# A graph layer on one core: where in a group the fetched tile's products and the edge products stand

## The chip, the cores and the metric

The kernel runs on one core of a Trainium2 chip. The metric is device time in microseconds (us) of one execution. Times from the trace come from one profiled execution; they count from the first instruction.

## The reference

N = 3125 nodes with D = 128 features, E = 50000 edges sorted by destination, R = 16 edge types, K = 8 node types.

```
h = maximum(layernorm(x), 0)
hW = einsum('nd,tdf->tnf', h, W_edge) + b_edge
msg = hW[etypes, src]; seg = dst * 16 + etypes
msg = msg / counts[seg]          # edges of that type into that node
agg = segment_sum(msg, dst)
hN = einsum('nd,tdf->tnf', h, W_node) + b_node
out = x + relu(hN[ntypes, arange(N)] + agg)
```

## The kernel before

The kernel sums the rows h of an edge's source first, by destination and edge type, into S (features x types x nodes), and applies the edge weights afterwards, for a block of 128 nodes at a time. There are 25 blocks.

The edges are cut into 391 tiles of 128, and two tiles make a pair, 196 in all. For each pair, GpSimd (POOL) gathers the 128 rows of a tile from `h_table` in HBM into a slot of G, one indirect DMA for each tile (L390); DVE builds one-hot matrices for the pair three ahead (`onehot`, L966); TensorE (PE) multiplies them (`sums`, L695, four products) into one of four PSUM banks; and DVE adds the bank into a window of S (`add`, L975). G has slots for 35 pairs. Before POOL gathers for a pair it waits until the gathers of the pair two before have landed (NEAR = 2).

Eight pairs make a group, and each group completes one block b. The pairs of a group are v = 0 to 7 in the code, so "pairs 2 to 4" in everyday counting are v1 to v3. The loop body is unrolled over 32 pairs, four groups; there are six bodies, 24 groups. In a group these steps stand between the pairs, in an order written out by hand on each engine:

- At v7 DVE multiplies the finished part of S by the reciprocal counts into Sn (`dve_scale`, L353, traced under the tile name union_a, the reciprocals as union_b). In the last pair of a body it first folds the ring's overhang back into S and clears it (L1021, L1025). ScalarE (ACT) then clears that part of S.
- PE forms the output of the block before in `out_ps`: the node part at v0 (`pe_out_node`, L328, L330), and the edge part in two halves (`pe_out_edge`, L337), 16 traced products each. DVE finishes the output from it (`dve_finish`, L360).
- The second tile of v7 is not gathered from HBM: DVE compares its source numbers with all node numbers (`dve_fetch`: a conversion, L262, then three mask parts over 9, 8 and 8 blocks, L267), PE multiplies the masks with `hh`, which holds all rows of h in SBUF (`pe_fetch`, L276, three parts of 9, 8 and 8 products), and ACT evicts the tile into G (`act_fetch`, L283). At v7 PE waits for it. So v7 has one gather and every other pair two.
- PE multiplies the nodes of the next block with its masks for the node types (`pe_node`, L317).
- The queue of SyncE (SP) has for each group: a load of the 64 KB source numbers (`src_row`, L255), a load of 1,024 KB reciprocal counts (L247) that waits until the scaling has released their buffer, and the store of an output block (L288), behind `dve_finish`, whose landing it waits for before it goes on.

Of the kernel before, what the change touches and what calls it, by code (L numbers as in the profile page):

```python
# [25 lines left out]
def gnn_layer(nc, x, src, dst, etype, ntype, w_edge, b_edge, w_node, b_node, out):  # L26
# [46 lines left out]
    with ctx:  # L73
# [185 lines left out]
        def dve_fetch(dve, b, p, use, part):  # L259
            if part == 0:  # L260
                dve.wait_ge(row_in[p], (use + 1) * 16)
                nc.vector.tensor_scalar(src_r16[:, p, :], src_row[:, p, :], float(-MID), None,  # L262
                                        ALU.add).then_inc(row_used, 1)
                dve.wait_ge(fetch_mm, b + 1)
                dve.wait_ge(row_used, b + 3)
            first, end = FETCH_PARTS[part]
            nc.vector.tensor_tensor(fetch[:, first:end, :],  # L267
                                    src_r16[:, p:p + 1, :].to_broadcast([P, end - first, P]),
                                    node_of[:, first:end, :], ALU.is_equal).then_inc(fetch_oh, 1)

        def pe_fetch(pe, b, part):
            pe.wait_ge(fetch_oh, 3 * b + part + 1)
            if part == 0:
                pe.wait_ge(fetched, b + 1)
            for k in range(*FETCH_PARTS[part]):
                last = nc.tensor.matmul(misc[:, 0:2 * D], fetch[:, k, :], hh[:, k, :],  # L276
                                        start=(k == 0), stop=(k == NB - 1))
            if part == 2:
                last.then_inc(fetch_mm, 1)
# [95 lines left out]
        def slot_of(pair):  # L375
            return (pair + BODY) % (BODY + LATE)
# [261 lines left out]
        def _(pe):  # L638
# [24 lines left out]
            with pe.If(bad < 1):  # L663
# [43 lines left out]
                def body(i, first):  # L707
                    for u in range(BODY):
                        if u % PPB == PPB - 1:
                            pe.wait_ge(fetched, 4 * i + u // PPB + 2)  # L710

                        added = u if first else LATE + i * PER + (u - 3 if u >= 4 else u - 5)
                        pair = i * BODY + LATE + u
                        sums(pair, (u + LATE) % 4, slot_of(pair), u % 4, added)
                        g, v = u // PPB, u % PPB
                        before = not (first and g == 0)
                        if v == 0 and before:
                            pe_out_node(pe, 4 * i + g - 1, (g - 1) % 2)
                        if v == 2 and before:
                            pe_out_edge(pe, 4 * i + g - 1, (g - 1) % 2, 0)  # L720
                        if v == 3 and before:
                            pe_out_edge(pe, 4 * i + g - 1, (g - 1) % 2, 1)
                        if v in (4, 5, 6):
                            pe_fetch(pe, 4 * i + g, v - 4)
                        if v == 6:
                            pe_node(pe, 4 * i + g + 1, (g + 1) % 2)
                body(0, True)
                for i in range(1, ITERS):
                    body(i, False)
# [40 lines left out]
        def _(dve):  # L770
# [156 lines left out]
            with dve.If(bad < 1):  # L927
# [74 lines left out]
                def body(i, first):  # L1002
                    n0 = LATE + i * PER
                    done = 0
                    for u in range(BODY):
                        pair = LATE + i * BODY + u
                        g, v = u // PPB, u % PPB
                        if u % 4 == 0:
                            at = windows(ring_i, LATE + i * BODY + u, 4, DVE)
                        ahead = pair + 3  # L1010

                        onehot((u + 3) % 4, seg[:, 2 * ahead:2 * ahead + 2])
                        if v in (1, 2, 3):
                            dve_fetch(dve, 4 * i + g, g % 2, 2 * i + g // 2, v - 1)
                        add(pair, (u + LATE) % 4, at[u % 4], n0 + done)
                        done += 1
                        if u == BODY - 1:

                            dve.wait_ge(zeroed, 4 * i + g + 1)
                            dve.wait_ge(s_add, n0 + done)  # L1020
                            nc.vector.tensor_tensor(S[:, :, 0:W], S[:, :, 0:W], S[:, :, RING:RING + W],  # L1021
                                                    ALU.add).then_inc(s_add, 1)
                            done += 1
                            dve.wait_ge(s_add, n0 + done)
                            nc.vector.memset(S[:, :, RING:RING + W], 0.0).then_inc(s_add, 1)  # L1025
                            done += 1
                        if v == PPB - 1:
                            dve.wait_ge(s_add, n0 + done)
                            dve_scale(dve, 4 * i + g, g % 2, g, 2 * i + g // 2)
                        if v == 5 and not (first and g == 0):  # L1030
                            dve_finish(dve, 4 * i + g - 1, (g - 1) % 2)
                    assert done == PER
                body(0, True)
# [83 lines left out]
```

## Time and profile before

| | us |
|---|---|
| three runs, median (lowest, highest) | 626.12 (618.73, 626.2) |
| the profiled execution | 624.48 |
| its span, first to last instruction | 622.6 |
| POOL busy | 403.1 (65%) |
| PE busy, matmuls | 432.1 (69%) |
| PE busy, weight loads | 351.4 (56%) |
| DVE busy | 365.7 (59%) |
| ACT busy | 172.6 (28%) |

The mean granted clock of TensorE is 0.91 of full speed. Matmuls are pipelined, so a busy PE is not a PE at its peak; and a share of busy time is a mean over stages. POOL's busy time counts a gather from its start to the end of its issue, not to its landing.

### The profile page before, as it was taken

What the parts mean: (1) busy time and instruction counts of PE and PEld (TensorE: products, weight loads), DVE (VectorE), ACT (ScalarE), POOL (GpSimd) and SP (SyncE); (2) the same over time, 40 slices, a digit from 0 to 9 for tenths busy, and PEclk for the clock granted to TensorE, in tenths of its full rate; (3) what the DMA queues carried; (4) which work ended last, traced back from release to release, by engine and by line L of the source; (5) the groups of instructions that cost most, each with busy time, mean ns of one, the idle gap of its engine ahead of it and who ended that gap; (6) DMA issues with size and microseconds to landing.
All of it is one profiled execution on the core that took longest, in us unless ns stands there. A gap on an engine that the chain in (4) does not pass through costs nothing.

```text
span 622.6 us, 9729 instructions
## 1 busy us (share of the span) xinstructions
PE 432.1 (69%) x3143; PEld 351.4 (56%) x3143; DVE 365.7 (59%) x913; ACT 172.6 (28%) x402; POOL 403.1 (65%) x384
## 2 busy tenths in 40 slices
PE   0269749976587576776687586686786676686587
PEld 0269538865366455655465365465665555466367
DVE  5966779875555555555546545546555546555553
ACT  2922424332312312312303303303303303312300
POOL 8077865666576677676666666667676667676670
PEclk9999969997987997888888987997888898998989
DMA  5542154332323323322313323313322313323310
GB/s 149 149 108 52 46 169 157 123 118 106 115 55 107 118 56 111 114 56 106 120 47 116 118 52 108 121 49 114 119 51 106 123 45 117 115 59 106 115 48 13
DMA packets 32497, 60.35 MB, mean 97 GB/s; under 512 B 7416, under 2 KB 22836, under 8 KB 29236
## 3 DMA queue, kind: packets, MB, share of 16 engines
q1 hardware_dynamic: 19372, 34.83, 16.6%
q0 software_dynamic: 11776, 24.14, 14.2%
q10 hardware_dynamic: 1296, 0.71, 0.5%
q8 instruction: 28, 0.46, 0.3%
q14 instruction: 25, 0.20, 0.1%
HBM read 56.01 MB, written 3.65 MB: 96 GB/s over the span
## 4 chain that ended last, share of the span: by engine, by line
PE 42%; DMA 26%; issue 23%; POOL 4%; DVE 2%; ACT 1%; SPq 1%; POOLq 0%; DVEq 0%; ACTq 0%
DMA G<-h_table,src_t 25%; PE out_ps L337 15%; PE acc L695 14%; PE misc L276 6%; PE out_ps L328 5%; POOL G L390 4%; DMA xs<-in_x_dram 1%; PE out_ps L330 1%; ACT union_a L545 1%; SPq L402 1%; PE misc L337 1%; DVE bsel L909 0%; PE misc L328 0%; DVE hh L828 0%; DVE nviol L889 0%
## 5 line engine op out<-in xcount | busy, mean ns | idle before, releaser
L390 POOL DMA_INDIRECT G<-h_table,src_t x368 | 389.6, 1059 | 202.9 <-issue 93.3
L695 PE MATMUL acc<-oh,G 128*128 128x384 f16 (+1 forms) x784 | 144.0, 316 | 154.2 <-issue 98.6
L975 DVE TENSOR_TENSOR S<-S,acc 128x384 f32 x196 | 108.1, 552 | 206.3 <-PE acc L695 206.0
L695 PEld LDWEIGHTS acc<-oh,G 128*128 128x128 f16 x784 | 73.1, 103 | 216.8 <-issue 138.2
L337 PE MATMUL out_ps<-w_all,union_a 128*128 128x128 f32 x768 | 117.7, 319 | 0.0
L337 PEld LDWEIGHTS out_ps<-w_all,union_a 128*128 128x128 f32 x768 | 113.6, 235 | 0.6
L966 DVE TENSOR_SCALAR oh<-iota,seg 128x224 f16<-128x224 f16 (+1 forms) x396 | 106.2, 335 | 9.8 <-issue 9.8
L283 ACT ACTIVATE G<-misc 128x256 f16<-128x256 f32 x24 | 9.2, 383 | 319.0 <-PE misc L276 319.0
L276 PE MATMUL misc<-hh,union_c 128*128 128x256 f16 x600 | 78.2, 275 | 0.0
L276 PEld LDWEIGHTS misc<-hh,union_c 128*128 128x128 f16 x600 | 59.0, 99 | 5.6
L296 ACT ACTIVATE dg<-id,wmask 128x128 f16<-128x128 f16 x200 | 60.7, 386 | 0.0
L309 ACT ACTIVATE S<-zcol 128x2048 f32<-128x2048 f32 x23 | 43.9, 1910 | 59.1 <-DVE union_a L353 59.1
L353 DVE TENSOR_TENSOR union_a<-S,union_b 128x2048 f32<-128x2048 f32 (+1 forms) x25 | 56.0, 2242 | 0.9
L328 PE MATMUL out_ps<-w_all,hN 128*128 128x128 f32 x384 | 54.1, 302 | 0.0
L267 DVE TENSOR_TENSOR union_c<-src_r,union_d 128x1024 f16<-128x1024 f16 (+1 forms) x72 | 50.7, 704 | 2.5
L328 PEld LDWEIGHTS out_ps<-w_all,hN 128*128 128x128 f32 x384 | 51.7, 216 | 0.1
L675 PE MATMUL acc<-union_c 128*16 128x44 f16 x392 | 31.0, 256 | 6.9 <-DVE union_c L933 6.9
L675 PEld LDWEIGHTS acc<-union_c 128*16 128x16 f16 x392 | 30.8, 114 | 7.0 <-DVE union_c L933 7.0
L317 PE MATMUL node_ps<-dg,hh 128*128 128x512 f16 x100 | 26.2, 385 | 0.0
L304 ACT ACTIVATE hN<-node_ps 128x1024 f32<-128x1024 f32 x25 | 25.0, 1000 | 0.0
L643 PE MATMUL acc<-id,union_b 128*128 128x128 f32 x12 | 2.8, 423 | 17.1 <-DVE union_b L839 17.1
L317 PEld LDWEIGHTS node_ps<-dg,hh 128*128 128x128 f16 x100 | 10.0, 100 | 6.8 <-issue 0.6
(97 smaller groups left out, 171.8 us busy)
## 6 DMA issues: line engine op xcount, KB each, us to landing
union_b<-rc_table SPq DMA_DIRECT2D x25, 1024.0 KB, 4.8
G<-h_table,src_t POOLq DMA_INDIRECT x368, 2.6
h_table<-hh SPq DMA_DIRECT2D x5, 320.0 KB, 2.5
src_row<-in_src_dram SPq DMA_DIRECT2D x24, 64.0 KB, 3.1
out_dram<-os SPq DMA_DIRECT2D x24, 64.0 KB
xs<-in_x_dram SPq DMA_DIRECT2D x4, 320.0 KB, 5.1
w_all<-in_L_gnn_W_node_dram SPq DMA_DIRECT2D x1, 512.0 KB
xs<-in_x_dram SPq DMA_DIRECT2D x1, 256.0 KB
```

Source lines behind the costliest of these rows:

```text
L267: nc.vector.tensor_tensor(fetch[:, first:end, :], src_r16[:, p:p + 1, :].to_broadcast([P, end - first, P]), node_of[:, first:end, :], ALU. ...
L276: last = nc.tensor.matmul(misc[:, 0:2 * D], fetch[:, k, :], hh[:, k, :], start=(k == 0), stop=(k == NB - 1))
L296: last = nc.scalar.activation(dg[:, p, k, :], id16[:, :], ACT.Copy, scale=wmask[:, bass.ds(b, 1), k])
L309: nc.scalar.activation(S[:, :, r * P:(r + 1) * P], zeros3, ACT.Copy).then_inc(zeroed, 1)
L328: nc.tensor.matmul(into[0:rows, 0:D], hN[:, p, k, 0:rows], w_all[:, R + k, :], start=(k == 0), stop=False)
L337: last = nc.tensor.matmul(into[0:rows, 0:D], Sn[:, p, t, 0:rows], w_all[:, t, :], start=False, stop=(t == R - 1))
L353: nc.vector.tensor_tensor(Sn[:, p, :, 0:rows], S[:, :, r * P:r * P + rows], rcb[:, p, :, 0:rows], ALU.mult).then_inc(scaled, 1)
L390: nc.gpsimd.indirect_dma_start(out=G[:, slot, :], out_offset=None, in_=h_table[:, :], in_offset=bass.IndirectOffsetOnAxis(ap=index, axis=0 ...
L675: last = nc.tensor.matmul(bank[0:R, v * WQ:(v + 1) * WQ], tcnt[:, q, :, 4 * v + a], ncnt[:, q, :, 4 * v + a], start=(a == 0), stop=(a == 3))
L695: last = nc.tensor.matmul(window[:, :, 0:w], G[:, 2 * g_slot + a, part * D:(part + 1) * D], oh[:, o, a, 0:R * w].rearrange("p (t n) -> p t ...
L966: last = nc.vector.tensor_scalar(oh[:, o, a, 0:width], iota_w[:, 0:width], cols[:, a:a + 1], None, ALU.is_equal)
L975: nc.vector.tensor_tensor(span, span, acc[bank][:, 0:R * W].rearrange("p (t n) -> p t n", n=W), ALU.add).then_inc(s_add, 1)
```

## The change

On PE the three parts of the fetched tile go from v4, v5, v6 to v1, v2, v3, the two halves of the edge products from v2, v3 to v4, v5, and the node product from v6 to v5. On DVE the three mask parts go from v1, v2, v3 to v0, v1, v2, and the finishing step from v5 to v6. ACT's, SP's and POOL's programs stay as they are.

```diff
                         if v == 0 and before:
                             pe_out_node(pe, 4 * i + g - 1, (g - 1) % 2)
-                        if v == 2 and before:
+                        if v == 4 and before:
                             pe_out_edge(pe, 4 * i + g - 1, (g - 1) % 2, 0)
-                        if v == 3 and before:
+                        if v == 5 and before:
                             pe_out_edge(pe, 4 * i + g - 1, (g - 1) % 2, 1)
-                        if v in (4, 5, 6):
-                            pe_fetch(pe, 4 * i + g, v - 4)
-                        if v == 6:
+                        if v in (1, 2, 3):
+                            pe_fetch(pe, 4 * i + g, v - 1)
+                        if v == 5:
                             pe_node(pe, 4 * i + g + 1, (g + 1) % 2)
...
                         onehot((u + 3) % 4, seg[:, 2 * ahead:2 * ahead + 2])
-                        if v in (1, 2, 3):
-                            dve_fetch(dve, 4 * i + g, g % 2, 2 * i + g // 2, v - 1)
+                        if v in (0, 1, 2):
+                            dve_fetch(dve, 4 * i + g, g % 2, 2 * i + g // 2, v)
                         add(pair, (u + LATE) % 4, at[u % 4], n0 + done)
...
-                        if v == 5 and not (first and g == 0):
+                        if v == 6 and not (first and g == 0):
                             dve_finish(dve, 4 * i + g - 1, (g - 1) % 2)
```

## Rows read from the trace of the kernel before

**Rows 1.** The page's fourth part: shares of the chain by line.

```profile
DMA G<-h_table,src_t 25%; PE out_ps L337 15%; PE acc L695 14%; PE misc L276 6%; PE out_ps L328 5%; POOL G L390 4%; DMA xs<-in_x_dram 1%; PE out_ps L330 1%; ACT union_a L545 1%; SPq L402 1%; PE misc L337 1%; DVE bsel L909 0%; PE misc L328 0%; DVE hh L828 0%; DVE nviol L889 0%
```

**Rows 2.** Timeline, POOL and DVE: start, length, engine, line, operation [idle before <-releaser].

```profile
343.75 0.95 POOL L390 DMA_INDIRECT G<-h_table,src_t  x1 [0.30 <-issue]
...
347.11 0.94 POOL L390 DMA_INDIRECT G<-h_table,src_t  x1 [1.16 <-PE acc L695]
...
349.99 2.29 DVE L353 TENSOR_TENSOR union_a<-S,union_b 128x2048 f32<-128x2048 f32 x1
350.85 2.25 POOL L390 DMA_INDIRECT G<-h_table,src_t  x1 [0.30 <-issue]
...
352.20 0.50 DVE L966 TENSOR_SCALAR oh<-iota,seg 128x224 f16<-128x224 f16 x2
...
358.14 0.94 POOL L390 DMA_INDIRECT G<-h_table,src_t  x1 [2.36 <-DMA G<-h_table,src_t]
...
361.88 0.94 POOL L390 DMA_INDIRECT G<-h_table,src_t  x1 [0.30 <-issue]
...
371.44 0.94 POOL L390 DMA_INDIRECT G<-h_table,src_t  x1 [2.31 <-PE acc L695]
```

**Rows 3.** Timeline, PE and DVE at the end of the group, v5 to v7.

```profile
343.89 0.68 PE L695 MATMUL acc<-oh,G 128*128 128x384 f16 x4 [0.91 <-issue]
...
344.70 0.56 DVE L975 TENSOR_TENSOR S<-S,acc 128x384 f32 x1 [1.60 <-PE acc L695]
...
345.18 0.28 DVE L360 SCALAR_TENSOR_TENSOR os<-out_ps,xs 128x128 f32<-128x128 f32 x1
...
346.33 0.68 PE L695 MATMUL acc<-oh,G 128*128 128x384 f16 x4 [0.89 <-issue]
...
346.85 1.04 PE L276 MATMUL misc<-hh,union_c 128*128 128x256 f16 x8
347.72 1.03 PE L317 MATMUL node_ps<-dg,hh 128*128 128x512 f16 x4
348.58 0.68 PE L695 MATMUL acc<-oh,G 128*128 128x384 f16 x4
```

**Rows 4.** Busy time by stretch (PE, PEld, DVE, ACT, POOL, PEclk, DMA, GB/s); chain pieces.

```profile
357.30:363.40 6.10, 6.03 (x26) 4.92 (x27) 3.08 (x8) 0.00 (x0) 4.04 (x5) 0.50 0.12 32
...
359.56 3.44 PE out_ps L337 x16
...
363.79 1.80 PE out_ps L337 x16
```

**Rows 5.** Timeline, SP's issues; DMA issues with KB and us to landing.

```profile
345.49 0.34 SPq L288 DMA_DIRECT2D out_dram<-os  x1
347.14 0.33 SPq L255 DMA_DIRECT2D src_row<-in_src_dram  x1
352.31 0.33 SPq L247 DMA_DIRECT2D union_b<-rc_table  x1
368.57 0.34 SPq L288 DMA_DIRECT2D out_dram<-os  x1
...
union_b<-rc_table SPq DMA_DIRECT2D x25, 1024.0 KB, 4.8
```

**Rows 6.** Timeline, POOL and DVE where a body of 32 pairs ends.

```profile
418.01 0.94 POOL L390 DMA_INDIRECT G<-h_table,src_t  x1 [0.85 <-PE acc L695]
...
422.08 2.29 DVE L353 TENSOR_TENSOR union_a<-S,union_b 128x2048 f32<-128x2048 f32 x1
...
423.29 1.90 POOL L390 DMA_INDIRECT G<-h_table,src_t  x1 [0.59 <-PE acc L695]
...
430.46 0.94 POOL L390 DMA_INDIRECT G<-h_table,src_t  x1 [1.33 <-DMA G<-h_table,src_t]
```

**Rows 7.** Timeline, DVE and POOL behind v1 of a later group.

```profile
476.74 0.67 DVE L267 TENSOR_TENSOR union_c<-src_r,union_d 128x1024 f16<-128x1024 f16 x1
476.98 1.24 POOL L390 DMA_INDIRECT G<-h_table,src_t  x1 [0.30 <-issue]
```

## The prediction

> **What bounds the kernel now.** I read the views in this order: the chain of waits, for what is on the path; the timeline of the gathers on POOL, for what paces them; then TensorE, DVE and SyncE in the same stretch, for what their events do to the gathers. Over the whole kernel the chain spends its largest single share, 25%, in landings of gathered rows [rows 1]. The reader is to see next that POOL, not TensorE, paces each group. A gather takes 0.94 us and the next starts 0.30 us later, one each 1.25 us; a group has 15, as pair v7 has one. That is 18.7 us, while one group takes 24.3 us from one first gather to the next (347.11 to 371.44) [rows 2]. The difference comes from three places.
>
> I call the gathers of pair vN of the next group Na and Nb; Z is the start of 0a. POOL runs two pairs ahead of TensorE, so DVE's last steps of a group fall on gathers 0a to 1b of the next. POOL may issue pair p only when p-2 has landed.
>
> First, 0a waits for 6b, because v7 has only one gather between: idle 1.16 us at 347.11, and 2.31 us at 371.44, where the 64 KB store (368.57) was issued less than 2 us behind 6b (two places ahead of 371.44, so near 367) [rows 2, 5]. Second, gather 1b starts at 350.85 and takes 2.25 us: it ends 0.82 us behind the end of the scaling on DVE (349.99 to 352.28), as if it asked for something 0.12 us after its start and got it only when the scaling was over [rows 2]. Third, the scaling's end, T = Z+5.17, releases SyncE's 1,024 KB load of the reciprocal counts, which takes 4.8 us [rows 5]; 1b, released at the same moment, lands with it, and 3a starts only at 358.14, T+5.86, after 2.36 us idle [rows 2].
>
> So there is a **loop**: 6b lands, TensorE does v6 and v7, DVE adds v7 and scales, the load goes out, 1b lands late, 3a to 6b follow at 1.25 us, 6b lands. What brings the scaling forward shortens a group one for one, what delays it lengthens it, and work beside the loop is free. TensorE waits for landings at v6 (346.33, 2.58 us behind 6b's start) and has 3.5 us of idle ahead of v1, so its total work bounds nothing.
>
> Twenty groups run so, 3 to 22 of 0 to 23. Fifteen as above; in the other five (3, 7, 11, 15, 19) the last pair of an unrolled body adds a wrap-around addition and a clearing, and the scaling starts at Z+4.07 (422.08-418.01) instead of Z+2.88 [rows 2, 6]. This is behind the request of 1b, at Z+3.86. There 1b passes free, 2a is blocked (1.90 us), and it is not 3a but 4a that waits, at T+6.09 (430.46 against 424.37): two more gathers are through by then [rows 6]. The later scaling costs nothing there. That is the trap in this case.
>
> **The change part by part.** No instruction is added or removed; on TensorE two edge halves go from v2, v3 to v4, v5, three fetch parts from v4 to v6 to v1 to v3, the node product from v6 to v5. On DVE the mask parts go one pair earlier, the finishing step one pair later, behind v6's addition.
>
> *TensorE, v1 to v4.* Behind the late landing the granted clock is 0.50 of full, the 1.2 GHz level, for 357.3 to 363.4 [rows 4]; there an edge half takes 3.44 us, at full clock 1.80 us, 1.9 times [rows 4]. A pair's own products take 0.52 us (346.33 to 346.85), a fetch part of eight 0.87 us (346.85 to 347.72) [rows 3]; I take the part of nine as 9/8 of that, 0.98. From 357.37 on, at 1.9 times: pair v1 1.0, part one 1.9, v2 1.0, part two 1.7; that is 362.9, and about 364.5 behind v3 and part three at mostly full clock. Gather 4b started at 361.88 and landed by about 364.5, so v4 starts on its landing; today it is 0.9 us behind. If all stays at the low clock, it is 1.0 us late.
>
> *TensorE, v5 to v7.* Today v6's landing is followed by the last fetch part (0.87), the node product (0.86) and the eviction that v7 needs: v7 starts at 348.58, 2.25 us behind v6 [rows 3]. After the change v5 starts on its landing, at 343.89, and is followed by an edge half and the node product: 0.52+1.80+0.86 = 3.2, so v6 starts at 347.1 and v7 on its own landing, near 347.6 (7a is issued 1.25 us behind 6b). TensorE gains 1.0 us at v7.
>
> *DVE, v6 to scaling.* It can't use all of it. The addition of v6 starts 0.81 us behind TensorE's start (344.70 against 343.89), the finishing step 0.48 us behind the addition [rows 3], the one-hots 0.20 us behind that; they take 0.50 us [rows 2] and overlap their neighbours by 0.08 us. So v7's addition starts at 347.1+0.81+0.48+0.20+0.42 = 349.0, against about 349.4 now. The finishing step, off the path today, is now 0.2 to 0.3 us of it. The scaling follows at Z+2.46: **0.42 us earlier**.
>
> *What this does, fifteen groups.* T comes 0.42 us earlier. But the scaling now starts ahead of 1a's request (Z+2.61), so 1a is blocked and 1b goes out 1.2 us behind T. The nearest row is the wrap group, where the gather behind the blocked one also waits for the load: T+6.09 instead of T+5.86, so +0.2. Net -0.2.
>
> *Five wrap groups.* The scaling starts at Z+4.07-0.42 = Z+3.65, now ahead of 1b's request at Z+3.86. 1b is blocked, and 3a waits until T+5.86 with T at Z+5.94: Z+11.8, and 4a at Z+14.3, against Z+12.45 today. **+1.9** each. The margin is 0.21 us, thin for a sum of six terms.
>
> *Mask parts.* Two-input operations on DVE hold gathers: a mask part from 476.74 to 477.41 makes the gather of 476.98 take 1.24 us instead of 0.94 [rows 7]. Today the second and third part fall behind v1's landing, on gathers inside the loop, in about half of the groups; I take 0.15 us a group for the third part, which now runs ahead of that landing. The first two come right behind the scaling and can hold 1b and 2a by 0.2 and 0.4 us, under the wait for the 1,024 KB load (2.36 us idle). Bounds 0 and -0.3; I take -0.15 in all twenty. If that cover is gone, it is +0.4.
> The Trainium skill (SBUF — State Buffer, Who interferes with whom) infers that a `tensor_tensor` does not stall a DMA issued from GpSimd, since it takes only the read interface of the shared pair; by that the wrap groups would lose nothing and the result would be the 617 of B below. The trace disagrees with the inference: the scaling is such an operation, and the 2.25 us gather ends 0.82 us behind it. The same section also says that two SBUF inputs contend with a GpSimd instruction that reads SBUF, which fits a gather that reads its indices there.
>
> *SyncE.* Its queue is store, wait for it, row load, then the load of counts when scaled. The finishing step starts at 348.4, the store at 348.7, the row load 1.65 us later at 350.3 [rows 5]; the count load is released at 351.9, so nothing queued behind is late by 1.5 us. The store no longer meets 6b (it meets 0b, whose landing has room): about -0.1 us on average, -2 us in all. The row load now precedes the count load by 1.5 instead of 5.2 us. It has 1/16 of its bytes, of 4.8 us 0.3 us; bounds 0 and 1.15 us, the latter what the store did to 6b (2.31 less 1.16). I take 0.1, +2 in all.
>
> *Waits that cost nothing.* The mask at v0 needs the row (loaded a group before) and the previous fetch, done at v3. The edge halves at v4 wait for the scaling, long over. v7's wait for the fetched tile becomes empty. The finishing step waits for the edge half at v5, ahead of v6's products on TensorE; out-node at v0 waits for the finishing step, over 3 us earlier. ACT evicts the tile at v3 and idles until the node product, now 0.2 us earlier. If one of these covers failed, TensorE's 3.5 us idle at v0 to v1 would take it.
>
> *Ends.* Groups 0 to 2 are start-up, with the same sums: 0. The closing products start 0.4 to 1.0 us earlier: -0.7.
>
> Sum: 15 x (-0.2) = -3; 5 x 1.9 = +9.5; 20 x (-0.15) = -3; store and row 0; ends -0.7: **+3 us** on the profiled execution's 624.5 us (span 622.6), so 627. The three runs before have median 626.1, 1.6 us above it: **628 us**.
>
> **The rivals.**
> *B, the wrap groups stay as they are.* If the scaling is ahead by at most 0.2 us, 1b still passes. Then 20 x (-0.2) - 3 - 0.7 = -8: 618. Here belongs the case that DVE holds no gather at all: 20 x (-0.42) - 0.7 = -9, 617. For a small lead: a margin of 0.21; against: TensorE's own chain would allow 1.0.
> *C, TensorE falls behind.* All of v1 to v4 at the low clock leaves v4 1.0 us late, of which 0.8 reaches v5: scaling 0.35 us later, 20 x (0.35-0.15) = +4: 630. Against: today the clock is back at 363.4.
> *D, mask parts are not hidden.* +0.4 in twenty groups, +8 on the forecast: 636. It decides if 3a starts as soon as 2b ends, which it does not today by 2 us.
> *E, the whole kernel runs like the wrap groups.* A scaling 1.0 us later than today passes 1b everywhere and saves about 1.2 us in fifteen groups: 608. Needs more lateness than C finds.
> *F, slower: the row load in front of the count load.* Should it delay the count load, and 1b with it, by the 1.15 us that the store cost 6b, that is 1.05 more in twenty groups, +21: 649. It decides from the point at which the row's data still moves when the count load starts, 1.5 us behind it; for it: both are of one queue; against: the 1/16 of bytes.
>
> **How the numbers follow.** Forecast 0.48, B 0.22, C 0.10, D 0.06, E 0.06, F 0.05, none of these 0.03. A measurement here can tell about 2% (12.5 us) from no change; the three runs alone spread by 7.5. The range goes from B with its spread of 4 to between D and F: 614 to 640; E and F stay out. Faster by over 2% (under 613.6): E and the tail of B, 0.10. Slower (over 638.6): F, part of D and the rest, 0.09. Within: 0.81. The forecast's own range is 620 to 636.
>
> **What would show it.** Right: v7 starts at Z+0.5 (today Z+1.5); scaling at Z+2.5 with 1a blocked (over 2 us) in ordinary groups; in wrap groups scaling at Z+3.65 and 1b blocked, 3a idle ahead. Only one mask part stretches a gather behind v1. Wrong: scaling later than Z+2.9, 3a later than T+6.3, or the blocked gather still 2a in wrap groups. What would upset all is another thing pacing POOL than the loop.

## The result, and the profile after

| | before | changed |
|---|---|---|
| median of 10 runs each, us | 623.46 (618.73 to 626.2) | 631.53 (628.26 to 633.65) |
| the profiled execution, its span | 624.48, 622.6 | 626.39, 624.6 |
| mean granted TensorE clock | 0.910 | 0.844 |

The ratio is 1.013, interval 1.0098 to 1.0162: the changed kernel is 1.3% slower. It was forecast at 628.0, 0.3% above the median of before that stood then; the time lies in the range and in "within 2%". In a second measurement of the same kernel the ratio was 1.0098 [1.0063, 1.0133]. So the direction and the range hold, and the size doesn't: the medians are 8.1 and 6.1 us apart where 2 to 3 were forecast, and 1.003 lies below both intervals. Ratios, here and below, leave out slow executions, over 1.5% above the fastest of their kernel; medians don't.

The granted clock is lower after the change. That is not what the loss comes from: in the ten timed executions it is 0.843 to 0.902 (median 0.889), and number 11 below, with the same clock (0.846 to 0.912, median 0.893), loses nothing against before. The executions of before with a clock under 0.89 have a median 2.1 us above the others' beside number 1 and 1.3 us below it beside number 11, so that the clock may be worth 2 us, not 6 to 8.

The page of the changed kernel first: the header, two groups and the chain's shares by line. A group's columns are instructions, busy us, mean ns, idle us ahead with its releaser.

```profile
span 624.6 us, 9729 instructions
PE 447.2 (72%) x3143; PEld 351.1 (56%) x3143; DVE 363.6 (58%) x913; ACT 172.7 (28%) x402; POOL 417.3 (67%) x384
...
DMA G<-h_table,src_t 23%; PE acc L695 13%; PE misc L276 10%; PE out_ps L337 10%; POOL G L390 6%; PE acc L675 5%; PE out_ps L328 3%; PE node_ps L317 2%; DMA xs<-in_x_dram 1%; DVE S L975 1%; ACT union_a L545 1%; DVE oh L966 1%; DVE union_a L353 1%; DVE union_c L267 1%; PE misc L337 1%
...
L390 POOL DMA_INDIRECT G<-h_table,src_t x368 | 403.7, 1097 | 191.1 <-issue 91.0
L276 PE MATMUL misc<-hh,union_c 128*128 128x256 f16 x600 | 99.8, 323 | 18.8 <-DVE union_c L267 18.7
```

Against [rows 1] the edge products (L337) fell from 15% of the chain to 10% and the fetch products (L276) rose from 6% to 10%. POOL is busy for 417.3 us instead of 403.1, with as many gathers: that is time in which gathers are held. A new wait stands at L276, 18.7 us for the mask.

Next an ordinary group: PE, POOL, DVE and SyncE's queue around the start Z = 440.55 of gather 0a. It answers to [rows 2, 3, 5].

```profile
440.35 1.20 PE L695 MATMUL acc<-oh,G 128*128 128x384 f16 x8
440.55 0.94 POOL L390 DMA_INDIRECT G<-h_table,src_t  x1 [1.30 <-DMA G<-h_table,src_t]
...
441.16 0.56 DVE L975 TENSOR_TENSOR S<-S,acc 128x384 f32 x1 [2.21 <-PE acc L695]
441.64 0.28 DVE L360 SCALAR_TENSOR_TENSOR os<-out_ps,xs 128x128 f32<-128x128 f32 x1
...
441.95 0.34 SPq L288 DMA_DIRECT2D out_dram<-os  x1
...
442.83 2.29 DVE L353 TENSOR_TENSOR union_a<-S,union_b 128x2048 f32<-128x2048 f32 x1
443.05 2.89 POOL L390 DMA_INDIRECT G<-h_table,src_t  x1 [0.31 <-issue]
444.31 0.33 SPq L255 DMA_DIRECT2D src_row<-in_src_dram  x1
445.15 0.33 SPq L247 DMA_DIRECT2D union_b<-rc_table  x1
...
446.24 1.12 POOL L390 DMA_INDIRECT G<-h_table,src_t  x1 [0.30 <-issue]
...
451.85 0.94 POOL L390 DMA_INDIRECT G<-h_table,src_t  x1 [1.69 <-DMA G<-h_table,src_t]
```

The mechanism forecast is there. The scaling starts at Z+2.28 (forecast Z+2.46, before Z+2.88), ahead of 1a's request at Z+2.61, and 1a is held until 0.82 us behind the scaling's end T = 445.12. v7's four products come right behind v6's (one row, x8, at Z-0.2). What was not forecast: the store is issued at 441.95, its landing holds the row load back to 444.31, and the count load follows 0.84 us behind that. 3a starts at T+6.73, where I expected about T+6.1.

A wrap group of the changed kernel (Z = 416.71), which answers to [rows 6]; POOL and DVE:

```profile
416.71 0.94 POOL L390 DMA_INDIRECT G<-h_table,src_t  x1 [1.61 <-DMA G<-h_table,src_t]
...
418.97 0.56 DVE L1021 TENSOR_TENSOR S<-S 128x384 f32<-128x384 f32 x1
...
420.09 2.29 DVE L353 TENSOR_TENSOR union_a<-S,union_b 128x2048 f32<-128x2048 f32 x1
420.65 2.55 POOL L390 DMA_INDIRECT G<-h_table,src_t  x1 [0.30 <-issue]
...
428.32 0.94 POOL L390 DMA_INDIRECT G<-h_table,src_t  x1 [2.15 <-DMA G<-h_table,src_t]
```

The trap closed as described: the scaling starts at Z+3.38, 1b (420.65) asks into it, and 3a waits until 428.32, T+5.94; before, 3a followed freely, and it was 4a that waited.

To size the steps I cut every group from 4 to 21 of both traces at the same four events. The means, in us (T is the scaling's end):

| | Z to T | T to 3a | 3a to 6b | 6b to next Z | a group |
|---|---|---|---|---|---|
| 14 ordinary, before | 5.17 | 6.05 | 9.10 | 3.46 | 23.77 |
| 14 ordinary, changed | 4.72 | 6.26 | 9.01 | 3.66 | 23.65 |
| the same, second profile | 4.65 | 6.44 | 9.00 | 3.65 | 23.73 |
| 4 wrap, before | 6.36 | 2.56 | 9.88 | 3.57 | 22.37 |
| 4 wrap, changed | 5.76 | 5.10 | 9.02 | 3.42 | 23.30 |

The second profile is that of the first experiment. An ordinary group gained 0.04 to 0.12 us where 0.35 was forecast. A wrap group lost 0.9: three of the four lost 1.4 (24.16, 23.84 and 23.20), one passed (22.00, scaling at Z+3.94, 0.21 us behind the start of 1b). From the fifth Z to the last, before takes 422.3 us, the changed kernel 424.3 and 425.3.

The same stretch in other terms: its 270 gathers are held for 29.7 us in all before and for 39.4 us after the change, and POOL waits between them, beyond the 0.30 us, for 55.7 and 47.8 us. So the change made holds 10 us longer and waits 8 us shorter.

One group blurs the means. Group 4 of the first profile still belongs to start-up: its scaling ends at Z+6.52 and 3a starts at T+2.54. Over the other 13 ordinary groups Z to T is 4.58 us and T to 3a 6.55 (second profile 4.64 and 6.40, before 5.17 and 5.92).

**Which gather is held has a sharp edge**, and it isn't where the prediction has it. Two scalings of the changed kernel (DVE) with the gather 1a beside each (POOL):

```profile
560.91 0.94 POOL L390 DMA_INDIRECT G<-h_table,src_t  x1 [0.30 <-issue]
560.91 2.33 DVE L353 TENSOR_TENSOR union_a<-S,union_b 128x2048 f32<-128x2048 f32 x1
...
585.87 2.29 DVE L353 TENSOR_TENSOR union_a<-S,union_b 128x2048 f32<-128x2048 f32 x1
585.91 3.06 POOL L390 DMA_INDIRECT G<-h_table,src_t  x1 [0.30 <-issue]
```

The first gather starts with the scaling and goes free; the second starts 0.05 us behind it (0.049 before rounding) and is held. It is so in all 14 traces: each of 265 gathers that started 0.05 us or more behind the scaling's start, and more than 0.12 us ahead of its end, ended 0.81 to 0.83 us behind that end, and of those that started from 0.6 us ahead to 0.04 us behind it none was held, but for the gathers that met the added clearings of numbers 2 and 4. So 1b is caught when the scaling starts ahead of about Z+3.70, not Z+3.86, and 1a ahead of about Z+2.45, not Z+2.61.

### The profile page after: what moved, and what is told of

Its sections match the earlier page's. It is cut to its first block, busy times and chain, and to the rows that moved or that the text cites. A ratio compares the mean times of both kernels' runs of the same rounds, so it can differ in the third digit from the quotient of the medians.

```text
span 624.6 us, 9729 instructions
## 1 busy us (share of the span) xinstructions
PE 447.2 (72%) x3143; PEld 351.1 (56%) x3143; DVE 363.6 (58%) x913; ACT 172.7 (28%) x402; POOL 417.3 (67%) x384
## 3 DMA queue, kind: packets, MB, share of 16 engines
HBM read 56.01 MB, written 3.65 MB: 96 GB/s over the span
## 4 chain that ended last, share of the span: by engine, by line
PE 45%; DMA 25%; issue 16%; DVE 6%; POOL 6%; ACT 1%; SPq 1%; DVEq 0%; POOLq 0%; ACTq 0%
DMA G<-h_table,src_t 23%; PE acc L695 13%; PE misc L276 10%; PE out_ps L337 10%; POOL G L390 6%; PE acc L675 5%; PE out_ps L328 3%; PE node_ps L317 2%; DMA xs<-in_x_dram 1%; DVE S L975 1%; ACT union_a L545 1%; DVE oh L966 1%; DVE union_a L353 1%; DVE union_c L267 1%; PE misc L337 1%
## 5 line engine op out<-in xcount | busy, mean ns | idle before, releaser
L390 POOL DMA_INDIRECT G<-h_table,src_t x368 | 403.7, 1097 | 191.1 <-issue 91.0
L695 PE MATMUL acc<-oh,G 128*128 128x384 f16 (+1 forms) x784 | 149.8, 325 | 121.4 <-issue 83.7
L975 DVE TENSOR_TENSOR S<-S,acc 128x384 f32 x196 | 108.0, 551 | 209.0 <-PE acc L695 208.7
L695 PEld LDWEIGHTS acc<-oh,G 128*128 128x128 f16 x784 | 75.6, 106 | 186.7 <-issue 116.2
L276 PE MATMUL misc<-hh,union_c 128*128 128x256 f16 x600 | 99.8, 323 | 18.8 <-DVE union_c L267 18.7
L337 PE MATMUL out_ps<-w_all,union_a 128*128 128x128 f32 x768 | 94.1, 276 | 0.0
L337 PEld LDWEIGHTS out_ps<-w_all,union_a 128*128 128x128 f32 x768 | 89.4, 192 | 0.0
L276 PEld LDWEIGHTS misc<-hh,union_c 128*128 128x128 f16 x600 | 68.3, 116 | 36.9 <-DVE union_c L267 21.1
L328 PE MATMUL out_ps<-w_all,hN 128*128 128x128 f32 x384 | 65.2, 342 | 0.3 <-DVE os L360 0.3
L328 PEld LDWEIGHTS out_ps<-w_all,hN 128*128 128x128 f32 x384 | 63.4, 258 | 1.7 <-ACT hN L304 1.2
L303 ACT ACTIVATE bs<-bsel 40x128 f32<-40x128 f32 x25 | 7.7, 309 | 145.5 <-PE node_ps L317 141.1
L643 PE MATMUL acc<-id,union_b 128*128 128x128 f32 x12 | 2.8, 423 | 17.2 <-DVE union_b L839 17.2
```

Source lines behind the costliest of these rows:

```text
L328: nc.tensor.matmul(into[0:rows, 0:D], hN[:, p, k, 0:rows], w_all[:, R + k, :], start=(k == 0), stop=False)
L337: last = nc.tensor.matmul(into[0:rows, 0:D], Sn[:, p, t, 0:rows], w_all[:, t, :], start=False, stop=(t == R - 1))
L390: nc.gpsimd.indirect_dma_start(out=G[:, slot, :], out_offset=None, in_=h_table[:, :], in_offset=bass.IndirectOffsetOnAxis(ap=index, axis=0 ...
L695: last = nc.tensor.matmul(window[:, :, 0:w], G[:, 2 * g_slot + a, part * D:(part + 1) * D], oh[:, o, a, 0:R * w].rearrange("p (t n) -> p t ...
L975: nc.vector.tensor_tensor(span, span, acc[bank][:, 0:R * W].rearrange("p (t n) -> p t n", n=W), ALU.add).then_inc(s_add, 1)
```

## The experiments

**1. The changed kernel again**, unchanged, to have its second trace and time beside the others.

> The changed kernel once more, as the measure for the other three. About 1.01 of the time before (the first comparison gave 1.013). In its trace the scaling should start some 3.2 us behind the landing that gather 0a waits for, against 3.74 before, and in three or four of the five wrap groups gather 1b should be the blocked one. If it comes out at 1.00, the loss is within what chips and runs differ by.

630.69 us against 624.55 of before, 1.0098 [1.0063, 1.0133], span 631.6. The steady stretch is within 1 us of the first profile's (425.3 and 424.3). Start-up isn't: the fifth gather start Z comes at 163.0 here and at 159.2 there, before at 158.7.

**2. Is it the catch of 1b in wrap groups? A delay ahead of the scaling**, made with a clearing of a spare tile, in the changed kernel.

```diff
+                        if u == BODY - 1:
+                            nc.vector.memset(pad[:, :], 0.0)
                         if v == PPB - 1:
                             dve.wait_ge(s_add, n0 + done)
                             dve_scale(...)
```

> The changed kernel with one idle clearing of an unused tile (384 columns, 0.38 us) on DVE ahead of the scaling, in the last pair of each unrolled body alone; nothing uses what it writes. Theory 1 (the scaling of the wrap groups now starts ahead of gather 1b's request and catches it): the added 0.38 us lets 1b pass, the wrap groups go from about 23.7 back to 22.2 us, and the kernel gets FASTER than the changed one by 4 to 7 us in spite of more work. Theory 2 (the loss is in how long 3a waits behind the load, not in which gather is caught): 0 to 2 us slower than the changed kernel. Theory 3 (noise): no difference.

631.50 us, 1.0105 [1.007, 1.014]: nothing gained, where 4 to 7 us were expected. Wrap groups took 24.2, 22.7, 24.05 and 24.4 us. 1b was still caught in three of four. In two of these 1a had been held by the folding addition (it ended 0.8 us behind it), so that 1b came later too, 0.27 us behind the scaling's start. In the third 1b started 0.19 us ahead of the scaling, which goes free elsewhere, but it met the added clearing. So the added clearing acts on what it should measure; number 4 shows it again.

**3. The row load behind the count load**, in the changed kernel, on SyncE's queue.

```diff
-                        if not (first and g < 2):
-                            sp_load_row(sp, 4 * i + g, g % 2)
                         sp_load_rc(sp, 4 * i + g, g % 2)
+                        if not (first and g < 2):
+                            sp_load_row(sp, 4 * i + g, g % 2)
```

> The changed kernel with the row load behind the count load in SyncE's queue instead of in front of it; same instructions. If the row load, now 1.5 us ahead of the count load, delays it and gather 1b with it (rival F of the prediction), the wait from the scaling's end to gather 3a shrinks from about 6.5 to 6.1 us or less and the kernel is 5 to 8 us faster than the changed one. If the longer wait is due to 1b going out 1.2 us behind the scaling's end, it stays near 6.5 us and the time within 2 us.

628.43 us, 1.007 [1.0039, 1.01]. Ordinary groups take 23.37 us, 0.3 less than the changed kernel's. Split by which gather was caught: T to 3a is 5.8 where it was 1b (7 groups), and still 6.5 where it was 1a (7 groups). The places explain it: the row load now goes out at T+0.40. Where 1b was caught, 1b started before that. Where 1a was caught, 1b starts only at T+1.12, so the row load is again in front of it. This edit takes the row load out of 1b's way in half of the groups only.

**4. The same delay in the kernel before**, in ordinary groups, three times the clearing: does a later scaling that lets 1b pass make ordinary groups as short as wrap groups?

```diff
+                        if v == PPB - 1 and u != BODY - 1:
+                            nc.vector.memset(pad[:, :], 0.0)
```

> The kernel before with an idle clearing of 1152 columns (about 1.2 us) on DVE ahead of the scaling, in all groups but the wrap ones; nothing uses what it writes. The loop theory with its rule of which gather is caught says: the scaling moves from 3.74 to about 4.94 us behind the landing, 1b passes, 2a is caught, 4a waits instead of 3a, and the fifteen ordinary groups fall from 23.8 to about 22.5 us: 15 to 20 us FASTER than the kernel before, with 1.2 us more on the path. If instead the path simply adds up, each group gets 1.2 us longer: 18 us slower. If DVE's scaling is off the path, no change.

637.37 us, 1.0218 [1.0171, 1.0265]: slower. Its timeline, DVE and POOL, Z = 352.91 (its lines stand one behind those of before):

```profile
356.02 1.02 DVE L1029 MEMSET pad<- 128x1152 f32 x1 [0.19 <-issue]
356.65 3.35 POOL L391 DMA_INDIRECT G<-h_table,src_t  x1 [0.30 <-issue]
356.96 2.23 DVE L354 TENSOR_TENSOR union_a<-S,union_b 128x2048 f32<-128x2048 f32 x1
...
365.06 0.94 POOL L391 DMA_INDIRECT G<-h_table,src_t  x1 [2.38 <-DMA G<-h_table,src_t]
```

The scaling starts at Z+4.05, behind 1b's request (356.77), yet 1b takes 3.35 us: the clearing runs at that moment, holds it, and the scaling takes over. That it is the clearing, the edge above shows: in 12 ordinary groups from 4 on 1b started 0.22 to 0.58 us ahead of the scaling and was held all the same, and without the clearing such gathers take 0.94 us. The kernel's own clearing of S (L1025 before, 24 pieces of 16 columns) holds none: 1b meets it in the wrap groups, five times in this trace and five in that of before, and takes 0.94 us. 3a starts at T+5.87. A tool that holds gathers itself can't test what holding costs. By what the loop says, all that was left was the later T (+1.07 us), of which 0.58 us reached the group; the rest fell on shorter stretches from T to 3a and from 3a to 6b.

**5. The delay made of work that holds nothing**: three copies that read PSUM, ahead of v7's addition, in ordinary groups of the kernel before. No such read had held a gather: in the trace of before, from 160 us on, 86 gathers ran into an addition (L975) 0.12 us behind their start, and they took 938 to 947 ns.

```diff
                     dve.wait_ge(pair_mm, BODY + pair + 1)
+                    for k in range(copies):
+                        nc.vector.tensor_copy(pad[:, k * R * W:(k + 1) * R * W], acc[bank][:, 0:R * W])
                     dve.wait_ge(s_add, adds)
...
-                        add(pair, (u + LATE) % 4, at[u % 4], n0 + done)
+                        add(pair, (u + LATE) % 4, at[u % 4], n0 + done, 3 if v == PPB - 1 and u != BODY - 1 else 0)
```

> The kernel before with three copies of v7's PSUM bank into an unused tile on DVE ahead of v7's addition, in the ordinary groups; nothing uses the copies. They read PSUM and so should hold no gather, other than the clearing of the earlier run, which held 1b itself. The scaling moves from 3.74 to about 5.1 us behind the landing. Rule of which gather is caught: 1b passes, 2a is caught, 4a waits; ordinary groups fall from 23.8 to about 22.7 us and the kernel is 12 to 18 us FASTER than before with 1.4 us more on the path of each group. If the path simply adds up: 15 x 1.4 = 20 us slower.

610.87 us against 623.49, **0.9799 [0.9769, 0.9829]**: 1.4 us of useless work in each of these groups makes the kernel 2% faster. Its timeline, Z = 342.92:

```profile
342.92 0.94 POOL L391 DMA_INDIRECT G<-h_table,src_t  x1 [1.22 <-PE acc L696]
...
345.11 1.49 DVE L975 COPY pad<-acc 128x384 f32<-128x384 f32 x3 [1.11 <-PE acc L696]
...
346.66 0.94 POOL L391 DMA_INDIRECT G<-h_table,src_t  x1 [0.30 <-issue]
347.09 2.29 DVE L354 TENSOR_TENSOR union_a<-S,union_b 128x2048 f32<-128x2048 f32 x1
347.91 2.29 POOL L391 DMA_INDIRECT G<-h_table,src_t  x1 [0.31 <-issue]
...
355.49 0.94 POOL L391 DMA_INDIRECT G<-h_table,src_t  x1 [1.36 <-DMA G<-h_table,src_t]
```

1b (346.66) starts 0.43 us ahead of the scaling and goes free, 2a is held, 4a waits until T+6.11. The 14 ordinary groups take 22.69 us instead of 23.77; that is rival E, brought about on purpose, with 1.1 us a group where the forecast had 1.2.

**6. The same tool in the changed kernel**, one copy, in wrap groups alone.

```diff
+                        add(pair, (u + LATE) % 4, at[u % 4], n0 + done, 1 if u == BODY - 1 else 0)
```

> The changed kernel with one such copy (about 0.5 us, reads PSUM) in the wrap groups alone. The scaling there moves from about 4.5 to 4.95 us behind the landing, so 1b (request at 4.72) should pass. Theory 1 (the trap costs the wrap groups 1.2 us or more): their period goes from 23.8 back to 22.3 us, 4 to 6 us faster than the changed kernel. If the gain fails to come although 1b passes, the trap is not where the loss is.

624.55 us, 0.9996 [0.9969, 1.0024]: the loss against before is gone. One wrap group, Z = 419.21:

```profile
420.69 0.56 DVE L975 COPY pad<-acc 128x384 f32<-128x384 f32 x1
...
422.93 2.34 DVE L354 TENSOR_TENSOR union_a<-S,union_b 128x2048 f32<-128x2048 f32 x1
422.95 0.94 POOL L391 DMA_INDIRECT G<-h_table,src_t  x1 [0.30 <-issue]
424.28 1.80 POOL L391 DMA_INDIRECT G<-h_table,src_t  x1 [0.39 <-issue]
```

The scaling starts at Z+3.72, 1b (422.95), 0.02 us behind it, goes free, and 2a is held: by the prediction's edge (Z+3.86) it would have been caught, by the measured one (Z+3.70) it is not. Groups 11 and 15 take 21.94 and 21.63 us; 19 was caught all the same (23.70; 1b started 0.07 us behind the scaling), and in 7 4a came unusually late (T+7.78; 23.70). The mean of the four is 22.74, 0.6 less than changed, so the traces give 2 to 3 us for this; the times give 6.

**7. Only the mask parts one pair earlier**, on the kernel before.

```diff
-                        if v in (1, 2, 3):
-                            dve_fetch(dve, 4 * i + g, g % 2, 2 * i + g // 2, v - 1)
+                        if v in (0, 1, 2):
+                            dve_fetch(dve, 4 * i + g, g % 2, 2 * i + g // 2, v)
```

> The kernel before with the DVE mask parts alone at v0 to v2; TensorE's order and the finishing step as before. The scaling keeps its place, so the wrap groups stay at 22.5 us. By the prediction: -0.15 us in twenty groups, 3 us faster. If instead mask parts behind the scaling cost gathers that nothing hides, or the first part holds TensorE up, 3 us or more slower. The start-up (to the fifth group) should stay as before: TensorE asks for the masks only at v4.

622.61 us, 0.9976 [0.9957, 0.9994]: 1.5 us gained (0.4 to 2.7 by the interval), 3 forecast; its trace is 3.7 us shorter than that of before from the fifth Z to the last. Rival D (masks not hidden) would have shown a loss of 5 to 8.

**8. The loop opened**: POOL may run three pairs ahead of the landings instead of two, in the kernel before.

```diff
-    NEAR = 2
+    NEAR = 3
```

> The kernel before with POOL allowed three pairs under way instead of two (NEAR = 3), the same gathers. If the loop is what paces the kernel (a late landing stops POOL), its waits go: 0a's 0.9 and 3a's 2 us a group, and a group takes about 18.7 + 1.8 us of holds = 20.5 to 21.5 us, the kernel 40 to 60 us faster. If landings are late because the DMA engines are full, POOL waits elsewhere and little changes.

566.41 us, **0.9059 [0.9032, 0.9086]**. The reader sees the cause in the waits of POOL (total us, times, longest us). Before:

```profile
POOL G L390 <- issue: 93.3, 271, 5.2
POOL G L390 <- PE acc L695: 51.2, 42, 3.0
POOL G L390 <- DMA G<-h_table,src_t: 42.1, 53, 4.2
```

With NEAR = 3:

```profile
POOL G L390 <- issue: 91.7, 290, 1.7
...
POOL G L390 <- DMA G<-h_table,src_t: 17.3, 55, 0.9
...
POOL G L390 <- PE acc L695: 6.9, 21, 0.8
```

The two waits behind landings and their products fall from 93.3 us to 24.2, nearly all of it 0.3 us between two gathers. A group takes 20.9 us, of which 18.7 are 15 gathers at 1.25 us and the rest is holds.

**9. The changed kernel with the loop open.** If the change's cost sits in the loop, it shrinks; if the masks were hidden by idle time, that cover is gone.

```diff
-    NEAR = 2
+    NEAR = 3
```

> The changed kernel with POOL allowed three pairs under way (NEAR = 3), to set against the kernel before with the same edit (0.906 of before). Without the loop the place of the scaling should no longer set the group's time; what is left of the change is the holds of gathers: the first mask parts behind the scaling are no longer hidden under a wait. By the loop theory the two placements differ by less than 0.5%, or the changed one is slower by the unhidden mask holds, up to 0.3 us in 20 groups, 1%. If the changed order had a cost of its own on TensorE, it would stay at 1.3% or grow.

571.76 us, 0.9221 [0.9194, 0.9249], 1.8% above number 8. The steady groups take 21.13 us, against 20.92. POOL's timeline of one group:

```profile
426.82 2.13 POOL L390 DMA_INDIRECT G<-h_table,src_t  x1 [0.30 <-issue]
429.25 1.12 POOL L390 DMA_INDIRECT G<-h_table,src_t  x1 [0.30 <-PE acc L695]
430.67 1.25 POOL L390 DMA_INDIRECT G<-h_table,src_t  x1 [0.30 <-issue]
```

and of a group of number 8:

```profile
424.40 2.95 POOL L390 DMA_INDIRECT G<-h_table,src_t  x1 [0.30 <-PE acc L695]
427.65 1.13 POOL L390 DMA_INDIRECT G<-h_table,src_t  x1 [0.30 <-issue]
429.08 0.94 POOL L390 DMA_INDIRECT G<-h_table,src_t  x1 [0.30 <-issue]
```

With the changed order the two further mask parts stretch the gathers behind the scaling to 1.25 us each, and no idle time swallows it: rival D's mechanism, at the place where its condition holds. That is 0.2 us a group, 3 to 4 us of the 10 by which the two ratios differ; the rest of them isn't settled. The expectation, at most 0.5 to 1% apart, missed: by its own words a difference that stays at 1.3% or grows speaks for a cost of the order on TensorE. Number 12 shows another one.

**10. NEAR = 4 in the kernel before.**

> The kernel before with four pairs under way. With three, POOL has almost no idle time left in the trace (a group 20.9 us: 18.7 of issue and 2.2 of holds), so four should bring less than 1% more; if landings still stopped it, 2% or more.

563.55 us, 0.908 [0.9052, 0.9108]: no different from NEAR = 3 (0.9059).

**11. The finishing step back at v5**, in the changed kernel; everything else stays changed.

```diff
-                        if v == 6 and not (first and g == 0):
+                        if v == 5 and not (first and g == 0):
                             dve_finish(dve, 4 * i + g - 1, (g - 1) % 2)
```

> The changed kernel with the finishing step of DVE back at v5, behind an edge half of the same pair on TensorE. It leaves the path between v6's and v7's additions, so the scaling starts 0.2 to 0.3 us earlier still (about 3.0 instead of 3.2 us behind the landing), 1a is held longer, and in the wrap groups 1b is caught for certain, as far as 4.72 is not passed. Ordinary groups 0.1 to 0.2 us shorter, wrap groups 0.2 us; the store goes out nearly 2 us earlier. 2 to 4 us faster than the changed kernel. If the store's old place (at the landing of 6b) was what cost, slower than that.

622.31 us against 621.08, 1.0019 [0.999, 1.0048]: the loss is gone here too, with about 5 us gained on the changed kernel where 2 to 4 were expected. POOL's and SyncE's issues around Z = 443.35:

```profile
442.91 0.34 SPq L288 DMA_DIRECT2D out_dram<-os  x1
443.35 0.94 POOL L390 DMA_INDIRECT G<-h_table,src_t  x1 [1.11 <-DMA G<-h_table,src_t]
444.54 0.33 SPq L255 DMA_DIRECT2D src_row<-in_src_dram  x1
...
445.85 2.83 POOL L390 DMA_INDIRECT G<-h_table,src_t  x1 [0.30 <-issue]
447.90 0.33 SPq L247 DMA_DIRECT2D union_b<-rc_table  x1
...
453.74 0.95 POOL L390 DMA_INDIRECT G<-h_table,src_t  x1 [0.83 <-PE acc L695]
```

1a is held as in the changed kernel (2.83 us), yet 3a starts at T+5.87 (T = 447.87). The row load now runs 3.4 us ahead of the count load, not 0.84. The 14 ordinary groups take 23.21 us (4.67 + 5.81 + 9.12 + 3.61 by the cut above). Group 4 is again one of start-up (T at Z+7.79, 3a at T+1.12); over the other 13, Z to T is 4.43 us, 0.15 to 0.2 less than in the changed kernel, and T to 3a 6.17, 0.2 to 0.4 less (0.4 to 0.5 by the medians). All four wrap groups are caught (mean 23.66).

**12. The changed kernel with NEAR = 4.**

> The changed kernel with four pairs under way. As with three: within 1% of the kernel before with the same edit. This is also the pair from which the better of all versions comes.

569.25 us, 0.9179 [0.915, 0.9208], 1.1% above number 10, where less than 1% was expected. From the fifth Z to the last it takes 381.9 us, number 10 371.4. POOL hardly waits in either (1.0 and 0.0 us beyond the 0.30), and its gathers are held for 44.0 us here and 34.4 there: 6.2 us more in holds of up to 0.35 us, as mask parts make them, and 3.3 in the long ones. So in that stretch, with the loop open, the changed order costs by holds, and TensorE hardly comes into it. The best kernels are the one before with NEAR 3 or 4.

## Why the prediction was right, and where it was not

**The loop bounds the kernel: shown.** Opened, it gives 9.4% (8); work put on it at the right place gives 2% back (5).

**TensorE, v1 to v7: right.** The clock is at 0.50 behind the gap as in [rows 4] (451 to 454 us in the group shown) and costs v4 nothing: in the medians of the ordinary groups v4, v5 and v7 start on their own landing, and v6 0.7 to 0.8 us behind it, as forecast. v7 starts at Z+0.3 to 0.7 in 21 of 28 (forecast Z+0.5, before Z+1.48 in [rows 3]). Rival C did not come.

**DVE to the scaling: right.** Forecast 0.42 us earlier, measured 0.45 and 0.52, without group 4 0.59 and 0.53. The finishing step takes 0.15 to 0.2 of it (Z to T is 4.43 with it at v5, 4.58 and 4.64 at v6), forecast 0.2 to 0.3.

**Wrap groups: right in kind, high in size, and closer than it knew.** 1b is caught and 3a waits until T+5.9. Forecast 1.75 us each with the masks' share, measured 1.4 in three of four; in two of these the scaling came earlier than the Z+3.65 of the sum, at Z+3.38 and Z+2.89. One passed, at Z+3.94. The prediction took it that a scaling still catches a gather if it starts up to 0.12 us behind the gather's start; it inferred that from the scaling's end. Measured, the scaling has to start 0.05 us ahead of the gather. So the margin of the forecast was 0.05 us, not 0.21: one group stood at Z+3.65 itself and was just caught, and that the two others were owes something to luck, as the sum does not have their earlier scaling. The same holds for 1a in ordinary groups: with the scaling at Z+2.46 it would just have passed. It was caught in 10 and 9 of the 14, as the scaling mostly came before Z+2.45. That the trap costs time, the groups show side by side (23.7 us caught, 22.0 and 22.1 passed, in the two profiles) and number 6.

**Catching 1a, +0.2: wrong cause.** The forecast took it from T+6.09 in a wrap group. In number 11, in groups 8 to 21, 1a is caught in the same way in ten, and 3a starts at T+5.68 to T+6.15, on average T+5.94, against T+5.92 in the same groups of before, where 1b is caught. The catch of 1a costs nothing by itself.

**The step that failed is SyncE's: "store and row 0".** I took 0.1 us for the row load's new place and 0.1 back for the store. The traces show both sides wrong. The gap from the row load to the count load was to be 1.5 us. It is about that where the row load follows the store, for whose landing it waits, by 1.6 us, in about half of the groups. In the others the store, now beside 0b, lands later, the row load follows by up to 2.95 us, and the gap shrinks, to 0.84 us in the group shown. T to 3a follows that gap. In groups 8 to 21 of both profiles of the changed kernel 3a starts at T+6.14 on average in the 13 ordinary groups where the row load is 1.3 us or more ahead, and at T+6.73 in the 9 where it is less than 1.2 us ahead; with it 3.3 us or more ahead (11) it is about T+5.9. So the store delays the row load, and the row load's data then moves beside the count load and 1b. Number 3 fits: there the row load is in front of 1b where 1a was caught, and 3a waits until T+6.5. That the store's own data takes a part isn't excluded. Together it is 0.5 us in each ordinary group (23.74 and 23.73 us with the finishing step at v6, 23.22 at v5, without group 4), of which DVE's earlier scaling is at most 0.2. And 6b to Z did not shrink for the store having left: in the means it grew by 0.2, in the medians by less than 0.1. Rival F named the place and the direction, with 1.15 us for it, over twice the size; and the forecast took the low end of that bound.

**Masks: about half.** -3 us forecast, -1.5 measured (7). Hidden in the loop, seen when it is open (9, 12).

**Start-up, "the same sums: 0": wrong in the trace, unsettled in the time.** While PE catches up in groups 0 to 2 it runs without idle time, and at v1 it now finds the mask not made, as DVE makes it behind the scaling. The changed kernel there, PE and DVE:

```profile
113.41 2.29 DVE L353 TENSOR_TENSOR union_a<-S,union_b 128x2048 f32<-128x2048 f32 x1
...
116.36 0.76 DVE L267 TENSOR_TENSOR union_c<-src_r,union_d 128x1152 f16<-128x1152 f16 x1
...
117.17 1.16 PE L276 MATMUL misc<-hh,union_c 128*128 128x256 f16 x9 [1.47 <-DVE union_c L267]
```

Two such groups took 15.55 and 15.73 us on PE instead of 13.65, in the second profile 17.0 and 17.2. I wrote that these covers fall on idle time of 3.5 us at v0 to v1; in start-up there is none. What of it reaches the end can't be told: the fifth Z is at 158.7 before, and at 159.2 and 163.0 in the changed kernel, but kernels with the old order on PE have it at 159.8 to 162.6 as well (4, 5, 7), and those with the new one at 160.0 to 165.4 (2, 3, 6, 11).

**The sum: near in the steady stretch partly by luck, short in all.** Forecast +3 us; the two profiles show +2.0 and +3.0 in the steady stretch, but there by smaller losses in wrap groups and smaller gains in ordinary ones, and the medians show +8.1 and +6.1. Outside that stretch the second profile is 6 us longer than before, 4.3 of them in start-up, and the first as long as before; the first profiled execution (626.39) is also faster than all ten timed ones. So 3 to 6 us of the medians are not placed. The trap (6: 6 us less), the finishing step's place (11: 5 less) and the row load (3: 2 less), with 1.5 gained by the masks, add up to more than the whole; each is known to about 2 us, and they share the same waits, so they don't add.

The Trainium skill (SBUF — State Buffer, Who interferes with whom) says that a DVE instruction with at most one SBUF input, outside the two-port modes, does not contend with GpSimd. For reads of PSUM the traces agree (86 additions without effect, and the copies in 5 and 6); the added clearing of number 4, which has no input, held gathers by this chip's trace, so there the measurement decides.

## What to carry to other kernels

When one engine's queue paces a loop, ask which of its instructions a blocking operation meets, not only how early that operation is: 0.4 us earlier cost 1.4 us in a wrap group here, and 1.4 us later saved 1.1 in an ordinary one. A reading that fits one end of a hold (0.82 us behind its end) does not place the other: look for the pair of rows that lie on either side of the edge. Of a step that is moved, follow what its completion sends out: here the finishing step costs DVE 0.15 to 0.2 us, while its store and the row load behind it came next to the one transfer on the path. And before reordering within such a loop, try its depth: one number, two pairs ahead or three, was worth seven times all that the orders differ by.

## What the runs showed of the hardware

- A gather issued from GpSimd that starts 0.05 us or more behind the start of a 128x2048 f32 product on DVE with two SBUF inputs is held until 0.81 to 0.83 us behind the product's end, up to 3.06 us instead of 0.94 (265 gathers in 14 traces); one that starts up to 0.04 us behind it goes free. An f16 mask part makes it 1.1 to 1.25 us.
- An added clearing of 128x1152 f32 in one piece holds it too (3.35 us together with the product behind it); the kernel's clearing of 128x384 f32 in 24 pieces of 16 holds none (10 gathers in two traces).
- DVE operations that read PSUM and one SBUF tile, or PSUM alone, hold none.
- A gather that starts about 1.1 us behind the scaling, beside the 1,024 KB load, is waited for until T+5.7 to 6.9 in groups 8 to 21. With the 64 KB row load 3.3 us or more ahead of the large load it is T+5.9 on average, with 1.3 us or more in the changed kernel T+6.1 to 6.2, with less than 1.2 us T+6.6.
